# One add and one store per pair of pieces in a graph attention loop, with register reads of four and sort loads cut at row 112

**Profiler page.** One profiled execution on the slowest core, in us unless ns is written; L12 is line 12 of the kernel. 1 busy time (PEld: TensorE's weight loads), 2 busy tenths in 40 slices (PEclk: granted clock), 3 DMA queues, 4 the chain that ended last, 5 costly groups with the idle time before them and its releaser, 6 DMA issues.

```text
span 7831.5 us, 119677 instructions
## 1 busy us (share of the span) xinstructions
PE 5394.5 (69%) x23535; PEld 3797.1 (48%) x23535; DVE 5643.8 (72%) x13697; ACT 2536.8 (32%) x8931; POOL 3719.4 (47%) x3949
## 2 busy tenths in 40 slices
PE   0147777773677767577747777699777777777798
PEld 0024444442344444233336666588655555555587
DVE  6857777736777777476379998711499999999666
ACT  0013323320222323011126666511355555555111
POOL 0057777711777766133347777500245544454111
PEclk9866667796666667688869999999889999999899
DMA  0023333322333333001145555555555555555211
GB/s 11 15 78 99 95 98 100 94 61 67 107 94 98 97 100 96 35 29 34 48 131 157 158 157 155 149 159 161 149 144 143 147 144 144 144 145 144 71 44 36
DMA packets 419172, 810.11 MB, mean 103 GB/s; under 512 B 74474, under 2 KB 267866, under 8 KB 418012
## 3 DMA queue, kind: packets, MB, share of 16 engines
q0 software_dynamic: 191488, 565.92, 26.3%
q1 hardware_dynamic: 224732, 230.95, 9.3%
q10 hardware_dynamic: 2304, 6.29, 0.3%
HBM read 680.15 MB, written 327.48 MB: 129 GB/s over the span
## 4 chain that ended last, share of the span: by engine, by line
PE 34%; DVE 32%; issue 14%; DVEq 5%; POOL 5%; DMA 4%; ACT 3%; SPq 2%; ACTq 1%; POOLq 0%
PE ps L714 7%; PE ps L1324 4%; POOL big L1210 4%; DVEq L194 4%; DVE big L1259 3%; PE ps L1550 3%; PE ps L1524 3%; DVE wreg L1643 3%; DVE ohb L661 3%; DVE big L671 2%; PE ps L1753 2%; PE ps L1770 2%; DVE big L331 2%; DVE big L332 2%; ACT big L457 2%
## 5 line engine op out<-in xcount | busy, mean ns | idle before, releaser
L714 PE MATMUL ps<-ring 128*128 x3528 | 1621.9, 595 | 872.5 <-DVE ohb L661 352.0
L714 PEld LDWEIGHTS ps<-ring 128*128 128x128 f32 x3528 | 781.5, 274 | 1374.7 <-issue 1356.1
L633 POOL DMA_INDIRECT ring<-in_x_dram,idx x832 | 834.0, 1002 | 714.9 <-DVEq L561 370.9
L695 ACT CAST ring<-ohb 128x128 f32<-128x128 bf16 x1764 | 523.4, 298 | 1864.3 <-DVE ohb L661 1830.3
L1446 POOL DMA_INDIRECT ring<-kv_d,gidx x728 | 688.5, 946 | 648.5 <-ACT gidx L1480 468.6
L633 POOL DMA_INDIRECT ring<-x_d,idx x832 | 829.0, 996 | 321.6 <-issue 229.2
L1210 POOL DMA_INDIRECT big<-x_d,idx x832 | 800.0, 962 | 349.1 <-issue 211.2
L1274 PE MATMUL ps<-big,ring 128*128 128x128 f32 x4928 | 734.9, 294 | 297.9 <-DVE big L1249 157.2
L671 DVE TENSOR_TENSOR big<-big,ps 128x257 f32 (+1 forms) x1764 | 756.7, 429 | 252.0 <-issue 87.2
L1274 PEld LDWEIGHTS ps<-big,ring 128*128 128x128 f32 x4928 | 628.7, 194 | 404.1 <-DVE big L1249 307.7
L661 DVE TENSOR_SCALAR ohb<-iotab,keyf,nbase 128x128 bf16<-128x128 bf16 x1764 | 579.8, 329 | 169.3 <-PE ps L718 80.1
(11 more groups left out here) (328 smaller groups left out, 9502.1 us busy)
## 6 DMA issues: line engine op xcount, KB each, us to landing
bas_d<-big SPq DMA_DIRECT2D x1232, 128.0 KB
att_d<-wreg SPq DMA_DIRECT2D x896, 132.0 KB
big<-bas_d SPq DMA_DIRECT2D x49, 1024.0 KB, 5.6
x_d<-ring SPq DMA_DIRECT2D x147, 128.0 KB, 1.7
ring<-in_x_dram,idx POOLq DMA_INDIRECT x832
ring<-x_d,idx POOLq DMA_INDIRECT x832
big<-x_d,idx POOLq DMA_INDIRECT x832
kv_d<-ring SPq DMA_DIRECT2D x49, 260.0 KB, 2.2
```

Source lines behind the costliest of these rows:

```text
L633: nc.gpsimd.indirect_dma_start(out=rows[:, j, :], out_offset=None, in_=table, in_offset=bass.IndirectOffsetOnAxis(ap=idx_of(c), axis=0)).t ...
L714: T.matmul(ps[k][:, 0:D], ohf[:, k, :], rows[:, slot, :].rearrange("p a d -> p (a d)"), start=True, stop=True)
```

**Old kernel.**

| what | value |
|---|---|
| time, median of 3 runs | 7836.93 us (7827.9 to 7837.15) |
| profiled execution, its own time | 7833.27 us |
| profiled execution, span | 7831.5 us |
| mean granted clock of TensorE | 0.834 |
| busy share of the span: PE, DVE, ACT, GpSimd (POOL) | 69%, 72%, 32%, 47% |
| attention, 6000 to 6800 us: PE, DVE, ACT, POOL busy | 592.4, 743.1, 423.0, 397.4 of 800 us |
| attention, same stretch: granted clock, DMA share, rate | 0.92, 0.53, 145 GB/s |
| first and last add of the attention (L1643) start at | 5634.7 and 7341.2 us |
| rate of the DMA, 15 to 55 us: sort loads alone | 25 to 27 GB/s |
| rate of the DMA, 55 to 62 us: weight loads beside them | 114 to 123 GB/s |

**Reference program.**

```python
# layers 0 and 1: sums over the edges of each target node
agg = jax.ops.segment_sum(x[src], dst, num_segments=N)
red = jax.ops.segment_sum(h[edge_src] + relvectors[edge_rel], edge_dst, num_segments=h.shape[0])
# layer 3: attention over the edges of each source node, 8 heads of 32
scores = jnp.einsum('phi,phi->ph', q[src], k[dst]) / jnp.sqrt(jnp.float32(H))
m = jax.ops.segment_max(scores, src, num_segments=nV)
e = jnp.exp(scores - m[src])
w = e / jax.ops.segment_sum(e, src, num_segments=nV)[src]
att = jax.ops.segment_sum(w[:, :, None] * v[dst], src, num_segments=nV).reshape(nV, N * H)
```

**Patch.** The third sort's table gives each group of nodes an even number of pieces, a pair never crosses groups, and the table grows from 896 to 928 entries. PE sums the two products of a pair into one PSUM tile (tiles 3 and 4 take turns), DVE adds it once, and SyncE issues one conditional store per pair. New functions make that table. In the attention PE reads four group numbers at a time instead of two; in the sum loops DVE and PE read four table entries at a time instead of six. The load of each sort input, one transfer of 127 rows and one of the last row, becomes three: 112 rows, 15 rows, the last row.

```diff
-NTAB = 896
+NTAB = 928
 B3 = 16
-N3 = 896
+N3 = 928
...
-        n_loads = [32 * sum(len(t.loads()) for t in sorts[:k + 1]) for k in range(3)]
+        n_loads = [48 * sum(len(t.loads()) for t in sorts[:k + 1]) for k in range(3)]
...
+        EVEN = 112
+
         def sort_loads_sp(sp, s):
             last_row, tail = P - 1, E - (P - 1) * FE
             sp.wait_ge(s.cleared, s.nth + 1)
             for arr, to in s.loads():
-                sp.dma_start(to[0:last_row, 0:FE], arr[0:last_row * FE].rearrange("(p f) -> p f", f=FE)).then_inc(s.loaded, 16)
+                for lo, hi in ((0, EVEN), (EVEN, last_row)):
+                    sp.dma_start(to[lo:hi, 0:FE], arr[lo * FE:hi * FE].rearrange("(p f) -> p f", f=FE)).then_inc(s.loaded, 16)
                 sp.dma_start(to[last_row:P, 0:tail], arr[last_row * FE:E].rearrange("(a f) -> a f", a=1)).then_inc(s.loaded, 16)
...
+        def even_groups(dve, s, q, first, last, n_tail):
...
+            for t in range(COLT):
+                n = n_tail if t == COLT - 1 else P
+                V.tensor_scalar(hit[0:n, 0, t, 0:NT + 1], iota_q[0:n, 0:NT + 1], pend_col[0:n, t:t + 1], None, ALU.is_gt)
+                done = V.tensor_scalar(hit[0:n, 1, t, 0:NT], iota_q[0:n, 0:NT], first_col[0:n, t:t + 1], None, ALU.is_ge)
+            done.then_inc(s.compared, 1)
+            before, upto, count, width = row_a[:, 0:NT + 1], row_b[:, 0:NT], row_c[:, 0:NT], row_d[:, 0:NT]
+            width_i = row_e[:, 0:NT].bitcast(I32)
+            dve.wait_ge(s.counted, s.nth * COLT + 1)
...
+            V.memset(pads[:, REAL:REAL + NT], -1024.0)
+            q.link(V.tensor_tensor(count, upto, before[:, 0:NT], ALU.subtract))
+            q.link(V.tensor_scalar(width_i, count, 1.0, 1.0, ALU.max, ALU.add))
+            q.link(V.tensor_scalar(width_i, width_i, 1, 1, ALU.logical_shift_right, ALU.logical_shift_left))
+            q.link(V.tensor_copy(width, width_i))
+            q.link(V.tensor_tensor_scan(thr[:, 0:NT], width, zero_w, 0.0, ALU.add, ALU.add))
+            V.tensor_tensor(drop[:, 0:NT], width, before[:, 1:NT + 1], ALU.subtract)
+            q.link(V.tensor_tensor(thr[:, REAL:REAL + NT], thr[:, 0:NT], width, ALU.subtract))
+            V.tensor_tensor(drop[:, 0:NT], drop[:, 0:NT], before[:, 0:NT], ALU.add)
+            q.link(V.tensor_tensor(thr[:, REAL:REAL + NT], thr[:, REAL:REAL + NT], count, ALU.add))
+            dve.sem_inc(s.ends, 1)
+            dve.wait_ge(s.endcols, s.nth + 2)
+            V.tensor_copy(shared[:, 0, :], ps[0][:, 1:2].broadcast_to([P, P]))
+            V.tensor_copy(shared[:, 1, :], ps[0][:, 2:3].broadcast_to([P, P]))
+            q.link(V.tensor_copy(pend_col[:, 0:1], ps[0][:, 0:1]))
+            V.tensor_scalar(ge[:, 0, 0:N3], iota_q[:, 0:N3], pend_col[:, 0:1], None, ALU.is_ge).then_inc(s.compared, 1)
+            dve.wait_ge(s.counted, s.nth * COLT + 2)
+
...
+            nq = s.pieces
+            win = win_row[:, 0:nq]
+            n_tail = CHUNKS - (COLT - 1) * P
+            if s is by_src:
+                even_groups(dve, s, q, first, last, n_tail)
+                for k in range(0, nq, 512):
+                    n = min(512, nq - k)
+                    q.link(V.tensor_tensor(last_row_q[0:1, k:k + n], iota_q[0:1, k:k + n], ps[4 + k // 512][0:1, 0:n], ALU.subtract))
+                    V.tensor_scalar(to["tab"][0:1, k:k + n], last_row_q[0:1, k:k + n], float(NCK - 1), None, ALU.min)
+                    q.link(V.tensor_copy(win[:, k:k + n], ps[1 + k // 512][:, 0:n]))
+            else:
+                V.memset(start[:, 0:1], 0.0)
...
@@ -654,20 +737,20 @@
             for q in range(NQ + G1):
                 k = q % G1
                 if q < NQ:
-                    if k == 0:
-                        of[:] = load_group(mybir.EngineType.DVE, chunk_i, q, G1, NCK - 1)
+                    if q % GRP == 0:
+                        of[:min(GRP, NQ - q)] = load_group(mybir.EngineType.DVE, chunk_i, q, min(GRP, NQ - q), NCK - 1)
                     if q >= G1:
                         dve.wait_ge(e["mm"], layer * NQ + q - G1 + 1)
-                    V.tensor_scalar(ohb[:, k, :], iotab[:, :], keyf[:, bass.ds(of[k], 1)], nbase[:, q:q + 1],
+                    V.tensor_scalar(ohb[:, k, :], iotab[:, :], keyf[:, bass.ds(of[q % GRP], 1)], nbase[:, q:q + 1],
                                     ALU.subtract, ALU.is_equal).then_inc(e["oh"], 1)
                 if q >= G1:
                     qq = q - G1
-                    if k == 0:
-                        at[:] = load_group(mybir.EngineType.DVE, win_i, qq, G1, NT)
+                    if qq % GRP == 0:
+                        at[:min(GRP, NQ - qq)] = load_group(mybir.EngineType.DVE, win_i, qq, min(GRP, NQ - qq), NT)
                     dve.wait_ge(e["mm"], layer * NQ + qq + 1)
                     if qq >= 1:
                         dve.wait_ge(e["acc"], layer * NQ + qq)
-                    here = agg[:, bass.ds(at[k], 1), 0:width].rearrange("p a w -> p (a w)")
+                    here = agg[:, bass.ds(at[qq % GRP], 1), 0:width].rearrange("p a w -> p (a w)")
...
@@ -699,23 +782,23 @@
         def sum_pe(pe, layer):
             T = nc.tensor
-            of = [None] * G1
+            of = [None] * GRP
             def step(q, j, i):
-                k = j % G1
-                if k == 0:
-                    of[:] = load_group(mybir.EngineType.PE, chunk_i, q, G1, NCK - 1)
+                k, a = j % G1, q % GRP
+                if a == 0:
+                    of[:min(GRP, NQ - q)] = load_group(mybir.EngineType.PE, chunk_i, q, min(GRP, NQ - q), NCK - 1)
                 pe.wait_ge(e["oh"], layer * NQ + q + 1)
-                pe.wait_ge(e["arrived"], of[k] + layer * NCK + 1)
+                pe.wait_ge(e["arrived"], of[a] + layer * NCK + 1)
                 if past(q, G1):
                     pe.wait_ge(e["acc"], layer * NQ + q - G1 + 1)
-                slot = bass.ds(of[k] % RING, 1)
+                slot = bass.ds(of[a] % RING, 1)
                 pe.wait_ge(e["ohf"], layer * NQ + q + 1)
                 T.matmul(ps[k][:, 0:D], ohf[:, k, :], rows[:, slot, :].rearrange("p a d -> p (a d)"), start=True, stop=True)
                 if layer == 0:
                     last = T.matmul(ps[k][:, D:D + 1], ohb[:, k, :], onesb[:, 0:1], start=True, stop=True)
                 else:
-                    last = T.matmul(ps[k][:, D:D + T16], ohb[:, k, :], t16oh[:, bass.ds(of[k], 1), :].rearrange("p a t -> p (a t)"),
+                    last = T.matmul(ps[k][:, D:D + T16], ohb[:, k, :], t16oh[:, bass.ds(of[a], 1), :].rearrange("p a t -> p (a t)"),
                                     start=True, stop=True)
                 last.then_inc(e["mm"], 1)
             walk(pe, NQ, U1, 0, step, flat=True)
@@ -1189,6 +1272,14 @@
                     sp.wait_ge(done, cc + 1)
                     sp.dma_start(to[bass.ds(b, 1), :, :].rearrange("a p f -> (a p) f"), sums[:, k, :], cond=is_last).then_inc(flushed[k], 16)
             return step
+
+        def flush_pairs(sp):
+            for u in range(N3 // 2):
+                if u % 2 == 0:
+                    codes = load_group(mybir.EngineType.SP, last_i, 2 * u, GRP, 2 * NT + 1)
+                b, is_last = codes[u % 2 * 2 + 1] // 2, codes[u % 2 * 2 + 1] % 2
+                sp.wait_ge(l3["acc"], u + 1)
+                sp.dma_start(att_d[bass.ds(b, 1), :, :].rearrange("a p f -> (a p) f"), acc[:, u % 8, :], cond=is_last).then_inc(flushed[u % 8], 16)
         SEEN = 2 * GRP
@@ -1502,6 +1593,7 @@
             T = nc.tensor
             pe.wait_ge(tabs_back, 16 * 5)
             pe.wait_ge(n2["kvS"], NT)
+            at = [None] * GRP
             def step(c, j, i):
                 if j % 2:
@@ -1516,13 +1608,14 @@
                     last.then_inc(b3["otr"], 1)
                 if live(c, 2, N3):
                     u, t = i * (R3 // 2) + (j - 2) // 2, (j - 2) // 2 % 2
-                    at = load_group(mybir.EngineType.PE, win_i, c - 2, 2, NT)
+                    if (j - 2) % GRP == 0:
+                        at[:] = load_group(mybir.EngineType.PE, win_i, c - 2, GRP, NT)
                     pe.wait_ge(l3["oht"], u + 1)
                     if past(c, 6):
                         pe.wait_ge(l3["prod"], u - 1)
                     for a in range(2):
                         last = T.matmul(ps[t][:, a * D:(a + 1) * D], ohT[:, t, a * P:(a + 1) * P],
-                                        QN[:, bass.ds(at[a], 1), :].rearrange("p a d -> p (a d)"), start=True, stop=True)
+                                        QN[:, bass.ds(at[(j - 2) % GRP + a], 1), :].rearrange("p a d -> p (a d)"), start=True, stop=True)
                     last.then_inc(l3["q"], 1)
                 if j % B3 == 8 and batch_at(c, j, i, 8) is not None:
                     b = batch_at(c, j, i, 8)
@@ -1544,10 +1637,10 @@
                 if live(c, LAG_PV, N3):
                     u, t, jj = i * (R3 // 2) + (j - LAG_PV) // 2, (j - LAG_PV) // 2 % 2, (j - LAG_PV) % R3
```

(129 more changed lines are left out.)

**Outcome.** Change in run time: -3.7%.

The changed kernel takes 7553.15 us (median, 7530.42 to 7557.04) against 7837.04 us: a ratio of 0.9634, 95% interval 0.9613 to 0.9654, 284 us less. Its profiled execution has a span of 7549.1 us at a mean granted clock of TensorE of 0.854, against 0.834 before.

The account below looks back on a forecast made before the run. DVE was taken to set the attention stage, GpSimd's gathers to limit the sum loops' gain. Attention 120 us, sort loads 78 us and register reads 100 us, about 300 us off 7837.04 us, gave 7537 us, range 7410 to 7650.

Parts of the forecast that it names:

- Sort loads: Loads at the start and as the first sum loop begins: stalls of 52.8 and 59.9 us, some 30% remaining, 78 us less.
- Register reads: Sum loops, reads of four for six: over 1 us off DVE per six pieces; 100 of 147 us counted.
- Attention: Attention stage, one add of each pair gone: batch 30.5 to 26.7 us, up to 157 us less, 120 us counted.
- The strongest rival: Loads and sum loops gain nothing, attention batch stays 30.5 us, two more cost 61 us: 7898 us; slower given 0.03.

**Why the prediction was right, and where it was not.**

The time was forecast at 7537 us and came at 7553 us, within the range. That it came so close is luck: two errors nearly cancel, some 90 us too much for the attention and some 55 us too little for the sort loads.

**Main cause.** The kernel is 284 us faster because two things that stood in front of the sum loops and in them went away: the slow loads of the sorts (with them put back alone the kernel took 141 us more) and the register reads of six (put back alone, 136 us more). The pairing of pieces, the largest part of the diff, is left with about 31 us in its stretch. That figure is the difference of two profiles, and other profiles of the same attention code put it at 24 to 46 us; no run undid the pairing alone, and it holds the single store per pair and PE's reads of four group numbers in the attention too. The two parts undone and the attention's 31 us come to 308 us, 24 us above the measured 284 us; the parts of the profiles, 134 + 112 + 31 = 277 us, come closer.

**Sort loads: the mechanism right, the size too small.** I had counted 78 us, from two stalls of DVE for the loads, 52.8 and 59.9 us, of which some 30% was to stay. With the loads put back, the profile is 45.5 us longer at the start, 51.9 us in the first sum loop and 36.4 us before the third sort's keys: 134 us. Less of the two stalls stayed than I took: the wait at the start fell from 52.8 to 7.6 us, because the loads then moved at 202 to 283 GB/s and not at the 120 I had assumed from the weight loads. And a third place was missed: at the third sort the loads sit on SyncE's queue ahead of the node stage's own, and DVE's wait there bears ScalarE's name (52.5 us before, 18.4 us after). A search for waits that name the loads can't find it. The 127 rows had moved at 25 to 27 GB/s, with a share of the 16 DMA engines' time of 0.06 (20 to 50 us), about one sixteenth; cut, the loads moved at 202 to 283 GB/s, with a share of 0.82 (14 to 24 us). The Trainium skill, "DMA: Bandwidth & Descriptors" (Why a DMA increments its semaphore by 16 and not by 1), says that such a transfer runs on the largest number of DMA engines, up to 16, that divides the outermost size of both its sides, and names 1 for 127 partitions; by that rule 112 rows use 16. By these rates and shares the traces agree.

**Register reads: right.** I had reasoned that reads of four in place of six take over 1 us off DVE per six pieces, but that GpSimd's gathers and their issue leave at most 147 us to win, and had counted 100 us. With reads of six put back the profile shows 112 us, of which 25.5 us lie between the two layers, where I had counted nothing: reads of six let GpSimd wait 154 us for free slots, reads of four 25 us. With the rows of the sum loops' gathers halved the layers shrink by 38.0 and 51.5 us, as much as GpSimd's own busy time (38.1 and 51.6 us): the loops do end at the gathers' pace. One thing was left out: the granted clock of the two loops rose with the change from 0.68 to 0.75, so part of the gain may be faster matmuls that freed the slots sooner.

**Attention: the step that failed.** I had subtracted 8 adds of 479 ns from a batch of 30.5 us, 3.8 us, and taken a flat 37 us off the 157 us that this gives, for what PE and the gathers would take back: 120 us. The stage gave 31 us. The batch went to 1675.4 / 58 = 28.9 us, 1.6 us less; over 56 batches that is 89 us, and two more batches of 28.9 us give 58 us back. Two terms were off. First, an add was worth its distance to the next start, not its duration. In the timeline of the kernel before:

```profile
6428.50 0.48 DVE L1643 SCALAR_TENSOR_TENSOR wreg<-ring,keep,ps 128x264 f32<-128x264 f32 x1
6428.90 0.68 DVE L1680 TENSOR_REDUCE big<-big 128x16 f32<-128x512 f32 x1
```

the next instruction starts 0.40 us after the add, and 0.40 us is the median over 94 adds in three stretches of this loop. So eight of them are 3.2 us, and the best case, an estimate from these rows, is 58 x 27.3 = 1582 us, 125 us less instead of 157. Second, the faster loop meets its gathers. With half the rows in each gather the adds took 1596 us, 27.5 us per batch, close to that best case; the same edit in the kernel before took the adds from 1706 to 1697 us only. So 64 to 87 us of the pairing's gain, against the five profiles with whole gathers, or 67 us of the kernel's time, went to the gathers, whose time the second add had covered. How much of that is GpSimd's shorter part, some 42 us by its own time, and how much the transfer, isn't settled: a run that changes only one of the two wasn't made. Nor are the gathers at GpSimd's own limit here: in 1600 us of this loop GpSimd waited 524 us for ScalarE to write the row indices of the next four gathers. Whether earlier indices would give the same gain as smaller gathers, no run shows.

**The strongest rival**, that a batch stays at 30.5 us and two more batches make the attention 61 us slower, together with loads and sum loops that gain nothing, was right in part in the attention only: the gathers did fill much of the gap, and the two batches cost 58 us, but the batch still fell by 1.6 us. The loads were slow because of their 127 rows, and the sum loops became 150 us shorter.

**What to carry to other kernels.**

Look for a transfer on a shared queue by what comes behind it in that queue: its cost can stand under another engine's name. Before an instruction is counted as gained, take its distance to the next start, and ask which engine's feed it had covered: an attention loop that kept VectorE busy at 93% hid 64 to 87 us of gathers. And where a loop has a feeder with a nearly fixed price per item (here 1.3 us per gather in the sum loops), that price times the items is the floor under everything else that is saved, until the feeder itself is changed.

**What the runs showed of the hardware.**

- A read of table entries into registers did not cost in proportion to its count. On PE alone, by medians: two entries 537 ns, four 331 ns, six 1467 ns in the kernel before and 831 ns with reads of six put back. One entry took 287 ns on GpSimd, four 298 to 342 ns by engine, six 1114 ns on DVE (807 to 1424). Three reads of four on DVE, 1026 ns, take less than one read of six.
- A gather of 64 rows instead of 128 takes GpSimd 901 ns instead of 946 ns: between these two sizes nearly all of its price is per gather, not per row. Whether fewer, larger gathers would lower the 1087 us per layer wasn't tried.
- A transfer of 127 rows of 3328 bytes ran at 25 to 27 GB/s; cut at row 112 the same bytes ran at 202 to 283 GB/s. The share of the 16 DMA engines' time was 0.06 and 0.82.
